# Eleven embedding tables instead of ten are looked up by one-hot matmuls

**Trace summary.** How to read it: one execution, slowest core, us unless ns; L and a number is a source line. 1 busy time by engine, 2 the same in 40 slices (tenths; PEclk the granted TensorE clock), 3 DMA queues, 4 the chain that set the end, 5 groups by cost and what they waited for, 6 DMA issues and landing times.

```text
span 134.6 us, 2034 instructions
## 1 busy us (share of the span) xinstructions
PE 112.9 (84%) x712; PEld 100.4 (75%) x712; DVE 68.8 (51%) x186; ACT 64.6 (48%) x152; POOL 75.8 (56%) x75
## 2 busy tenths in 40 slices
PE   6419999798999979869299999199999469999893
PEld 6317878586888856859299999099999369899691
DVE  6159999979989970060730060930060912198301
ACT  7346779979699780150701150701150701388120
POOL 3778878888888987787777778778710000000100
PEclk9999999999999999999968999968999977999999
DMA  4999999999993779522122122122200000000000
GB/s 49 225 254 247 261 245 239 239 239 243 239 245 89 273 251 268 170 58 55 43 74 61 41 58 57 46 68 63 54 24 0 0 15 5 0 2 0 12 3 1
DMA packets 7033, 15.20 MB, mean 113 GB/s; under 512 B 2094, under 2 KB 3022, under 8 KB 6896
## 3 DMA queue, kind: packets, MB, share of 16 engines
q1 hardware_dynamic: 4816, 10.61, 31.5%
q0 software_dynamic: 2208, 4.48, 13.1%
HBM read 14.87 MB, written 0.00 MB: 111 GB/s over the span
## 4 chain that ended last, share of the span: by engine, by line
PE 59%; DMA 13%; ACT 9%; DVE 7%; issue 5%; SPq 5%; ACTq 0%; POOLq 0%; DVEq 0%
PE pG L534 22%; PE pG L475 14%; PE pH L496 13%; DMA tbl<-in_tbl 10%; DVE Z L287 6%; PE pT L445 4%; PE pF L454 4%; ACT away L312 3%; DMA Z<-Z 3%; ACT hot L317 2%; ACT ET L322 2%; SPq L226 1%; SPq L223 1%; ACT Z L287 1%; PE pT L496 1%
## 5 line engine op out<-in xcount | busy, mean ns | idle before, releaser
L260 POOL DMA_INDIRECT rows<-in_tbl,ids_sb x68 | 74.7, 1098 | 21.7 <-issue 19.8
L287 DVE COPY Z<-pG 26x112 f32<-26x112 f32 (+3 forms) x80 | 19.0, 237 | 38.9 <-PE pG L534 37.9
L534 PE MATMUL pG<-ET 128*122 128x104 f32 x256 | 30.5, 275 | 2.0 <-DVE Z L287 1.2
L534 PEld LDWEIGHTS pG<-ET 128*122 128x122 f32 x256 | 29.6, 192 | 2.8 <-DVE Z L287 1.6
L287 ACT COPY Z<-pG 26x112 f32<-26x112 f32 (+3 forms) x80 | 18.2, 227 | 26.4 <-PE pG L534 25.3
L475 PE MATMUL pG<-hot,high 125*128 125x512 f32 x80 | 23.4, 416 | 7.0 <-ACT high L301 4.8
L395 DVE TENSOR_SCALAR hot<-ids_b,row_f 125x512 fp32r<-125x512 int32 x65 | 27.2, 485 | 2.7 <-DMA ids_b<-in_ids_t 2.7
L475 PEld LDWEIGHTS pG<-hot,high 125*128 125x128 f32 x80 | 15.2, 198 | 11.5 <-ACT high L301 5.0
L475 PE MATMUL pG<-hot,low 125*128 125x512 f32 x80 | 22.3, 402 | 0.0
L496 PE MATMUL pH<-Z,W1Z 128*128 128x128 f32 x112 | 18.4, 321 | 3.2 <-DVE Z L287 1.6
L496 PEld LDWEIGHTS pH<-Z,W1Z 128*128 128x128 f32 x112 | 16.8, 232 | 4.1 <-DMA Z<-Z 2.2
(11 more groups left out here) (34 smaller groups left out, 51.8 us busy)
## 6 DMA issues: line engine op xcount, KB each, us to landing
tbl<-in_tbl SPq DMA_DIRECT2D x10, 448.0 KB
ids_b<-in_ids_t SPq DMA_DIRECT2D x10, 256.0 KB, 13.3
rows<-in_tbl,ids_sb POOLq DMA_INDIRECT x68, 3.4
W1Z<-in_w_tiles SPq DMA_DIRECT2D x1, 1024.0 KB, 5.1
tbl<-in_tbl SPq DMA_DIRECT2D x10, 52.0 KB
W1A_B<-in_w_ab SPq DMA_DIRECT2D x1, 512.0 KB, 3.8
W2S<-in_W_top SPq DMA_DIRECT2D x1, 512.0 KB
botT<-in_bottom_t SPq DMA_DIRECT2D x1, 256.0 KB, 4.1
```

Of the source, the lines that this page charges most:

```text
L260: pool.indirect_dma_start(out=rows[:, c % 2, slot[f], :], out_offset=None, in_=tables[f][:, :], in_offset=bass.IndirectOffsetOnAxis(ap=ids ...
L287: last = engine_copy(Z[QUAD * r:QUAD * r + COLS, c % 2, FIRST_TILE[r]:FIRST_TILE[r] + n, at:at + count * PER_GRAM].rearrange("m t (j s a) ...
L534: last = nc.tensor.matmul(pG[0:GRAM_ROWS, at:at + PER_GRAM * COLS], four.rearrange("d s f -> d (s f)")[:, 0:GRAM_ROWS], four[:, :, 1:FEAT] ...
```

**Starting point.**

- time, median of 3 runs: 136.83 us (135.61 to 140.03)
- time of the profiled execution: 136.57 us
- its span: 134.6 us
- mean granted TensorE clock: 0.962
- TensorE matmul busy: 112.9 us (84%)
- VectorE busy: 68.8 us (51%)
- ScalarE busy: 64.6 us (48%)
- GpSimd busy: 75.8 us (56%)
- DMA moved: 15.20 MB, mean 113 GB/s
- end of the last lookup's move to ET: 54.30 us
- first gram matmul: 54.44 us

**Task.**

```python
e = jnp.stack([tbl_f[ids[:, f]] for f in range(27)], axis=1)     # 512 x 27 x 128
inter = jnp.einsum('bfd,bgd->bfg', e, e)
x = inter.reshape(512, 27 * 27)[:, TRIL_IDX]                     # 351 pairs f > g
h = jnp.concatenate([bottom, x, bottom], axis=1)                 # 512 x 607
h = jnp.maximum(h @ W_top1 + b_top1, 0.0)                        # 512
h = jnp.maximum(h @ W_top2 + b_top2, 0.0)                        # 256
y = h @ W_top3                                                   # 1
```

**Change tried.** One constant is raised. `plan_tables` then puts eleven of the twelve 1000-row tables on the one-hot path and leaves sixteen to the gathers, in place of seventeen. By its rule, ten meant that tables 17 and 25 were gathered (runs [0,1], [4-7], [8,9], [13], [16-19], [22-25]); eleven leaves only table 17 (runs [0,1], [4-7], [8,9], [13], [16-19], [22-24]). In the last chunk the last run is split: [22-24] and [25] before, [22,23] and [24] after.

```diff
@@ -14,7 +14,7 @@
 P = 128
 QUAD = 32
 PER_GRAM = P // QUAD
-N_ONE_HOT = 10
+N_ONE_HOT = 11
 WARM_UP = (20, 14)
 TABLE_RING = 5
 TABLE_K = 8
```

**Predicted.** The prediction took the lookups to bound the kernel until 54.4 us, then mostly TensorE; +3.7 us for the eleventh lookup less 0.5 us given back made +3.2 us on 136.83, or 140.0 us, range 138.7 to 141.3.

**After the run.** New time over old: 1.0128, so slower.

| | before | changed |
|---|---|---|
| time, median (range), 10 runs each, first measurement | 136.48 us (135.44 to 140.03) | 138.33 us (137.23 to 140.72) |
| ratio, first measurement | | 1.0128 (95% interval 1.0075 to 1.0181) |
| time of the profiled execution | 136.57 us | 139.22 us |
| its span | 134.6 us | 137.3 us |
| mean granted TensorE clock of that execution | 0.962 | 0.938 |

The kernel became slower, by 1.85 us by the medians of the first measurement and by 3.33 us by those of the second.

What follows compares the result with a forecast made beforehand.

Steps and rivals of the forecast that it cites:

- the back-to-back price of its 16 matmuls: Ahead of the first gram: the eleventh lookup's operands are ready, so its matmuls run without a stall, 3.67 us.
- the gathers are off the path: On GpSimd: four gathers go without effect, since transposes wait for PSUM moved by VectorE, not for rows.
- what goes gives back some 0.5 us: Over the chunks: removed transposes plus perhaps 0.1 us from smaller moves to ET, 0.5 us subtracted in the sum.
- three transposes' saving: In the three chunks after chunk 0: one transpose less each, 0.11 us or up to twice that, 0.3 to 0.6 us.
- the weights would come late but not be missed: On the DMA queues: weights behind the new table's load come a few us late, without anything missing them.
- +3.2 us on 136.83, or 140.0 us: Whole kernel: +3.7 us for the lookup less 0.5 us for what goes, 2.3% slower; chance of slower 0.64.
- shorter turns between transposes and moves: Every chunk: 0.3 us saved beyond the transposes, 1.2 us more back, 138.8 us, inside 2%; chance of same 0.34.

**Why the prediction was right in kind and wrong in size.**

The main cause of the outcome is the eleventh lookup. It stands whole on the path to the first gram: from the arrival of a table early in the lookups to that gram it took 37.62 and 37.71 us with eleven tables and 34.03 and 34.05 us with ten, 3.6 us more. The rows that it replaces give back some 0.4 us. Net it is 3.2 us, of which the first measurement showed 1.85 us (138.33 us for 136.48, ratio 1.0128, interval 1.0075 to 1.0181) and a second one, made later, 3.33 us (139.40 us for 136.07, ratio 1.0256, interval 1.0194 to 1.0319).

**That the lookup would cost the back-to-back price of its 16 matmuls, 3.7 us, because its operands are ready in time: right.** The last two lookups took 7.56 us together, the tenth alone had taken 3.94 us, so 3.62 us came on top. VectorE was through with its blocks at 52.77 us, the first gram started at 57.81 us, and ScalarE waited 3.02 us for TensorE's result. With the eleventh lookup added alone, its result unused and all rows still gathered, the stretch took 37.68 us, 3.65 us more than before.

**That the gathers are off the path and what goes gives back some 0.5 us, most of it as transposes: the amount was right to 0.1 us, in part by luck.** With TensorE's waits filled by matmuls of zeros in both kernels, so that the clock stayed at full speed behind the first gram, the change took off 0.39 us from the first gram to the end, and all of it in chunk 1 (12.11 us for 12.51). In chunk 2 (13.99 us in both) the transpose that went was made up by waiting: TensorE's last wait there, for ScalarE, grew from 0.3 to 0.4 us. So the forecast of three transposes' saving, "0.3 to 0.6 us", had the amount and not the place. With the gathers and transposes of table 25 left out alone, and nothing put in their place, the trace was 0.28 us shorter behind the first gram, and the times could not tell so little from nothing. And of the 0.40 us of chunk 1 only 0.11 us was the transpose itself (0.44 us for four, 0.33 us for three); 0.29 us lay in the dense matmuls around it, for a reason that the traces leave open.

**That the weights would come late but not be missed: right.** W1AB was summed from 52.77 to 53.44 us, ahead of the gram at 57.81 us, and no wait for a weight appears among TensorE's waits.

**The step that failed: "+3.2 us on 136.83, or 140.0 us".** The terms of the difference held, but their sum was taken for the difference of two medians, on a base of three runs, and what executions of one kernel differ by was put at nothing; the range of 138.7 to 141.3 us left too little for it. Of the 1.67 us between 140.0 us and the 138.33 us measured, 0.35 us is the base, 136.83 us where ten runs gave 136.48; the other 1.3 us is the difference, 1.85 us for 3.2. The second measurement, 139.40 us, lies inside the range. Two things scatter, and neither belongs to the change. The granted clock: behind TensorE's waits in chunks 1 and 2 it falls from 1.00 to 0.50, the lower of its two levels (1.2 and 2.4 GHz), in some executions and not in others: in six traces without filled waits it fell in chunk 1 in four and in chunk 2 in five. The kernel before took 13.84 us for chunk 1 in one trace and 12.74 us in another, 15.24 and 13.99 us for chunk 2; the changed kernel 12.10 and 13.72 us, 16.25 and 15.05 us. One low stretch costs some 1.1 to 1.6 us, a long one 2.3 us. And the table's arrival: 20.41 and 19.06 us in the two traces of before. Together they put 3.7 us between two spans of one kernel, 134.6 and 130.9 us, more than the whole change. The three times known beforehand, 135.61, 136.83 and 140.03 us, already showed a scatter of that size, and the mean clock of 0.962 showed that the clock falls somewhere.

The Trainium skill, page "TensorE: Matmul & The Clock Gate", section "What's actually happening", says that the hardware's watch on TensorE's activity runs freely and is not restarted with a kernel, so that the same kernel changes clock at other points in other runs. The traces agree in the outcome, though none shows the watch itself: one kernel, unaltered, had its chunk 1 at a clock of 0.88 in one execution and at 1.00 in another.

**The way in which it might have ended "not slower", shorter turns between transposes and moves that bring back 1.2 us more: did not happen.** The wait of the transposes for VectorE's moves is 5.7 us in both kernels.

What stays open is why the first measurement came out 1.35 us under the sum, and not only that it could. The two intervals of the changed kernel do not overlap, each counts only the scatter of its own runs, and each of the first medians has a single trace; in that pair the clock and the rows together gave the changed kernel 1.74 us in chunk 1, and the clock took 1.01 us in chunk 2. The second measurement was made on another chip than the experiments with altered kernels, and which chip the first was made on is not known; before took 136.07, 135.97 and 136.48 us in these three. All 16 runs of the changed kernel together have a median of 138.8 us, all 55 of before 136.1 us. That a shift of 3.4 us is given back by better placed waits was tested and is refuted: the eleventh lookup alone, with nearly that shift, cost 4.05 us by the medians, and the changed kernel, timed again, 3.33 us.

**What to carry to other kernels.**

Moving one table from a gather that nobody waits for to matmuls that everybody waits for costs the matmuls' back-to-back time, and what it saves on the same engine later may be eaten by the next wait; read each saving from the stage that it lies in. Where the engine on the path has waits behind which its clock falls, look at two traces of the unaltered kernel before giving a range: what they differ by goes into the range, and the sum of a change of 2% is known no better than that from one set of runs. Cheap work of no effect in such waits takes the clock out of a comparison of traces and is itself worth a trial: filled with matmuls of zeros, the kernel before fell from 135.97 to 132.78 us, though its times still ranged over 3.9 us.

**What the runs showed of the hardware that was not expected.**

- Matmuls of zeros, 128x128 in f16, kept the granted clock at 1.00 through chunks 0 to 2 in both filled traces, where the six traces without them had it at 0.50 for some us in chunk 0 six times, in chunk 1 four times and in chunk 2 five times, though TensorE still waited 3.1 us in three waits for VectorE's moves instead of 5.7 us. From the waits of TensorE in the filled kernel before, who waited for whom, us in total, times, longest:

```profile
PE pT L445 <- DVE ET L272: 3.1, 3, 1.6
```

- A low-clock stretch showed no cost in chunk 0: from the second gram unit to chunk 1's first it took 13.35 us in the first trace of before, with the clock down to 0.50 from 68 to 72 us, and 13.47 us in the filled kernel, with the clock at 1.00 throughout. There TensorE waited 1.17 us for a DMA that moves Z, a wait that the trace of before does not have in this chunk; start us, duration us, engine, line, and in brackets the idle time before:

```profile
71.82 2.05 PE L496 MATMUL pH<-Z,W1Z 128*128 128x128 f32 x16 [1.17 <-DMA Z<-Z]
```

- With the same code and bytes to load, the chain's wait for a table ended at 19.06 us in one execution of before and at 20.41 us in another, and what followed up to the first gram took 34.05 and 34.03 us.
